# Moving one GpSimd operation of a layer norm behind a group of four row scatters

### What is the reference?

```python
x = _layernorm(x + attention(x))              # x1: 8192 tokens of 128
logits = einsum('sbh,eh->sbe', x, router_w)
expert = argmax(logits, axis=-1)              # one expert for each token
for e in range(8):
    mask = (expert == e)[..., None]
    xe = where(mask, x, 0.0)
    g, u = xe @ gate_w[e].T, xe @ up_w[e].T
    out = out + where(mask, (silu(g) * u) @ down_w[e].T, 0.0)
x = _layernorm(x + out)
```

### Which lines change?

On GpSimd, in the tail, the wait for ScalarE's `ln_ln` and the `pow` (`ln_r`) now come after the four scatters of window 13 instead of ahead of them. Nothing else is altered: the same instructions run with the same operands.

```diff
             if b.tail:
                 w0 = SORTED[w - 1] + 13
                 q_times_s(p, NCH - 1)
                 sort_to(w0, (NW - 3) * TW)
                 context(p)
+                sort_to((NW - 3) * TW, (NW - 2) * TW)
                 b.wait(act, "ln_ln", p)
                 mul("ln_r", p, rstd[:, :], rstd[:, :], minus_half[:, :].to_broadcast([P, TW]), ALU.pow)
-                sort_to((NW - 3) * TW, (NW - 2) * TW)
                 sort_to((NW - 2) * TW, (NW - 1) * TW)
                 sort_to((NW - 1) * TW, NW * TW)
```

### What does the profiler show before the change?

One profiled execution on the slowest core, in us unless ns is written; L12 is line 12 of the kernel. 1 busy time (PEld: TensorE's weight loads), 2 busy tenths in 40 slices (PEclk: granted clock), 3 DMA queues, 4 the chain that ended last, 5 costly groups with the idle time before them and its releaser, 6 DMA issues.

```text
span 785.4 us, 13851 instructions
## 1 busy us (share of the span) xinstructions
PE 659.5 (84%) x3513; PEld 502.7 (64%) x3513; DVE 632.3 (81%) x1701; ACT 415.3 (53%) x1313; POOL 601.7 (77%) x758
## 2 busy tenths in 40 slices
PE   8778699898989889999998978576689878999980
PEld 3445374755747556574654746465579778999980
DVE  3899999999999999999999999996953525666430
ACT  6736455656566546655556566233224335666651
POOL 2888797989999999999999999996733354444673
PEclk9879798989999999898999999788759989999996
DMA  6833233351433416333262432217254456677630
GB/s 172 198 95 97 65 101 87 80 151 53 128 102 89 129 54 148 92 100 96 83 155 64 116 91 74 71 37 268 67 176 150 148 179 203 230 239 235 212 116 5
DMA packets 135919, 97.28 MB, mean 124 GB/s; under 512 B 95630, under 2 KB 110225, under 8 KB 135714
## 3 DMA queue, kind: packets, MB, share of 16 engines
q1 hardware_dynamic: 130514, 87.55, 38.7%
q0 software_dynamic: 4320, 8.43, 3.3%
q10 hardware_dynamic: 1008, 0.43, 0.2%
HBM read 39.80 MB, written 31.43 MB: 91 GB/s over the span
## 4 chain that ended last, share of the span: by engine, by line
PE 33%; DVE 32%; POOL 17%; issue 7%; ACT 6%; DMA 1%; another core or an unknown queue 1%; DVEq 0%; ACTq 0%; POOLq 0%
PE banks L434 11%; DVE banks L1903 6%; PE banks L447 5%; DVE banks L1877 5%; DVE upd L1891 5%; POOL q_prod L1308 4%; DVE prod L1861 4%; DVE banks L1887 3%; DVE mix L1881 3%; PE banks L750 3%; POOL u L1308 2%; DVE upd L1872 2%; PE banks L674 2%; POOL solve L1308 2%; POOL x_sorted L346 2%
## 5 line engine op out<-in xcount | busy, mean ns | idle before, releaser
L1308 POOL TENSOR_TENSOR q_prod<-s_keep,q_gam 128x512 f32<-128x512 f32 x128 | 140.7, 1100 | 16.5 <-ACT s_keep L1006 9.0
L1006 ACT ACTIVATE s_keep<-banks 128x128 f32<-128x128 f32 x128 | 50.3, 393 | 170.1 <-DVE upd L1891 164.1
L750 PE MATMUL banks<-q_prod,ident 128*128 128x240 f32 (+1 forms) x496 | 113.7, 384 | 20.8 <-POOL q_prod L1308 20.7
L750 PEld LDWEIGHTS banks<-q_prod,ident 128*128 128x128 f32 x496 | 94.6, 195 | 41.2 <-POOL q_prod L1308 30.3
L434 PE MATMUL banks<-xs_t,w_tile 128*128 128x128 f32 x852 | 111.6, 282 | 8.6 <-issue 5.1
L543 POOL DMA_INDIRECT out<-rows_out,xs x71 | 70.1, 987 | 60.3 <-ACT rows_out L524 51.6
L1903 DVE TENSOR_REDUCE banks<-upd 128x128 f32<-128x640 f32 x128 | 105.7, 826 | 7.4 <-DVE upd L1891 0.5
L434 PEld LDWEIGHTS banks<-xs_t,w_tile 128*128 128x128 f32 x852 | 104.8, 198 | 10.3 <-issue 7.5
L578 DVE TENSOR_TENSOR hid<-banks,silu 128x384 f32<-128x384 f32 x71 | 39.6, 557 | 71.9 <-PE banks L434 39.6
L1877 DVE TENSOR_REDUCE banks<-prod 128x64 f32<-128x576 f32 x128 | 93.7, 732 | 0.0
L1861 DVE TENSOR_TENSOR prod<-banks,k_gam 128x512 f32<-128x512 f32 x128 | 88.3, 690 | 3.4
(11 more groups left out here) (224 smaller groups left out, 1481.1 us busy)
## 6 DMA issues: line engine op xcount, KB each, us to landing
w_tile<-gate_up_we SPq DMA_DIRECT2D x71, 352.0 KB
xs<-x_sorted SPq DMA_DIRECT2D x71, 64.5 KB, 1.9
x_ct<-in_x_ct SPq DMA_DIRECT2D x16, 256.0 KB, 2.9
k_dram<-kq_s SPq DMA_DIRECT2D x16, 256.0 KB, 2.9
q_dram<-kq_s SPq DMA_DIRECT2D x16, 256.0 KB, 3.8
out<-v_s SPq DMA_DIRECT2D x16, 256.0 KB, 2.6
out<-beta SPq DMA_DIRECT2D x16, 256.0 KB, 3.5
k_h<-k_dram SPq DMA_DIRECT2D x16, 256.0 KB, 3.3
```

Of the source, the lines that this page charges most:

```text
L750: i = mm(out, ident[:, :], q_prod[m][:, d, :, 1 - m:], start=(m == 0 and d == 0), stop=(d == DH - 1), skip_group_check=True)
L1308: b.step(label, win, lambda: tt(out, x, y, op))
```

### What were the times without the change?

| | |
|---|---|
| Median of 3 runs | 788.46 us |
| Profiled execution, its own time | 787.26 us |
| Profiled span | 785.4 us |
| TensorE busy | 659.5 us (84%) |
| VectorE busy | 632.3 us (81%) |
| ScalarE busy | 415.3 us (53%) |
| GpSimd busy | 601.7 us (77%) |
| TensorE clock granted, mean of the span | 0.909 |
| L434, gate and up matmuls of 71 expert tiles | 111.6 us, 12 matmuls a tile |
| L346, scatters into `x_sorted` | 64, 994 ns each |
| Chain that ended last, share of L434 | 11%, the largest |

### What was predicted before the run?

Short steps passing between engines, with expert tiles between them on TensorE, bound the tail; after about 650 us TensorE's tiles alone. 6.7 - 0.4 + 1.2 - 0.5 = 7.0 us gave 795.5 us, between 792.0 and 798.5 us.

### What happened to the run time?

The kernel now needs 0.81% more time.

The changed kernel takes 794.70 us (median of 7 runs, 794.16 to 798.99), against 789.39 us for the kernel before (7 runs, 787.26 to 791.46). The ratio is 1.0081, with a 95% interval of 1.0061 to 1.0100: slower by 6.4 us (4.8 to 7.9). The two medians alone lie 5.3 us apart, which is within that interval.

The account below looks back on a forecast made before the run.

Parts of the forecast that it names:

- Nothing is brought forward: GpSimd, tail: window 13's four scatters waited for their place, ready at 601.63 us, not for the pow, so start no earlier.
- 6.7 us later at the transposes: TensorE, window 15's transposes: they wait for the rows scaled after the late pow and begin at about 609.4 us, 6.7 us later.
- 0.4 us given back at ScalarE: ScalarE, behind the row scaling: 0.4 us of idle time there is given back, taken off the sum.
- The slower clock, 1.2 us: TensorE, after its idle time: it may come back at a lower clock, which adds 1.2 us.
- Stalls that shrink, 0.5 us off: Stalls at 613 to 618 us may shrink meanwhile; 0.5 us taken off.
- Later waits take the delay up: TensorE, tile 17's rows: the 4.62 us wait and 2.2 us idle absorb the delay, 788.5 us; chance within 0.3% 0.05.

### Why was the prediction right, and where its terms were off?

**The cause of the slowdown.** The changed kernel is 6.4 us slower (ratio 1.0081, 1.0061 to 1.0100) because GpSimd issues four scatters before it runs the `pow` that TensorE's queue is waiting for. TensorE stood idle for 6.12 us ahead of window 15's transposes, where it had no idle time before. The first expert tile behind the transposes (tile 5, counted from 0) started 6.35 us later, and the end came 6.54 us later, all counted from the last layer norm's `rstd<-var` on ScalarE. With only the wait for the place moved ahead of the `pow` TensorE idled 1.08 us, with two scatters as well 3.58 us, with four 6.12 us. This is a straight line with 1.26 us for each scatter. It is the idle time and the delay at tile 5 that follow this line; the run times scatter too much to show it (7.2 us slower, 4.4 to 10.1, with two scatters).

**Nothing is brought forward: right.** The prediction said that window 13's scatters would start no earlier, since their place was ready only after the old `pow`. The first scatter started 3.11 us behind `rstd<-var` both before (601.92 less 598.81) and after (600.88 less 597.77).

**6.7 us later at the transposes: right, within 0.4 us.** The transposes came 6.3 us later (10.22 us behind `rstd<-var`, against 3.93). The `pow` was forecast 8.0 us later and was 7.65 us later. The sum had carried over the 0.30 us that stand between two scatters, but the `pow` started 0.03 us after the last scatter.

**0.4 us given back at ScalarE: right, and paid again at once.** Before, 1.06 us passed from the transposes to tile 5, of which TensorE waited 0.35 us for ScalarE. After, that wait was gone, but the transposes ran slowly, and 1.12 us passed. With matmuls put into the wait, so that the clock stayed up, it was 0.54 us.

**The slower clock, 1.2 us: the mechanism was right, but its net size changed from profile to profile.** After the idle time the clock granted to TensorE over the next 4 us was 0.60, a mix of the levels 1.2 and 2.4 GHz; the transposes took 1.12 instead of 0.60 us, and tile 5's gates and up projections 2.49 instead of 1.58 us. Between tile 5 and tile 6 this cost 0.8 us (5.07 against 4.29 us). With matmuls put into the wait the same steps ran at a granted clock of 1.00 and took 4.09 us. The Trainium skill, in "TensorE: Matmul & The Clock Gate", Part 1, describes a clock gate that halves the rate of an array which has been idle; the trace agrees, with the transposes 1.9 times as long. In this pair of profiles the loss was given back, because the kernel before had a slow tile of its own a little later: tile 9 took 2.87 us after TensorE had idled 2.40 us, at a granted clock of 0.51 from 618.5 to 622 us, and after the change it took 1.58 us. These are the two tiles, before and after:

```profile
618.51 2.87 PE L434 MATMUL banks<-xs_t,w_tile 128*128 128x128 f32 x12 [2.40 <-issue]
```

```profile
624.06 1.58 PE L434 MATMUL banks<-xs_t,w_tile 128*128 128x128 f32 x12 [1.05 <-ACT silu L475]
```

And these are the averages over stretches, of the kernel before and then of the kernel after (stretch, length, busy us of PE, PEld, DVE, ACT, POOL with counts, granted clock, DMA share, GB/s):

```profile
618.50:622.00 3.50, 3.49 (x16) 3.50 (x17) 2.48 (x9) 0.81 (x4) 2.13 (x3) 0.51 0.17 57
```

```profile
608.00:612.00 4.00, 4.00 (x23) 4.00 (x23) 1.06 (x3) 2.32 (x9) 0.00 (x0) 0.60 0.00 0
620.00:624.00 4.00, 2.77 (x19) 2.35 (x19) 2.48 (x21) 1.24 (x6) 1.66 (x2) 1.00 0.42 158
```

That was luck of the pair. When both kernels were run and profiled once more, the idle time was again 6.12 us and the delay at tile 5 again 6.35 us, but the kernel before had no such slow tile there, and the changed kernel still ran at a granted clock of 0.50 five microseconds after its transposes began. From tile 5 to tile 6 it took 6.45 us, against 4.82 us. The delay was 7.9 us at tile 16 and 7.2 us at tile 60, so there the slow clock did add to the total.

**Stalls that shrink, 0.5 us off: mis-sized together with the clock.** In the first pair the delay was 6.35 us at tile 5, 7.1 us at tile 6, 7.6 us at tile 8 and 6.3 us at tile 10. From tile 5 on clock and stalls thus cancelled to within 0.3 us, where the prediction had 0.7 us left over. Its 7.0 us were 0.5 us over the 6.5 us of these traces; in the second pair the delay at tile 60 was 0.2 us over the prediction's. The sum is right to half a microsecond partly because such differences cancel. That the 795.5 us forecast came so close to the 794.70 us measured has a second reason: it was counted from 788.46 us, and in seven runs the kernel before took 789.39 us.

**Later waits take the delay up: rightly put aside.** The strongest way out was that a later wait of TensorE would absorb the delay: 4.62 us for the rows of tile 17. The wait was 4.35 us after the change and came 6.4 us later, counted from `rstd<-var`. SyncE's eleven weight loads stand ahead of those rows, and the last of them needs the buffer of tile 10. They ended 6.4 us later as well (32.07 us behind `rstd<-var`, against 25.70), right behind tile 10's up projection in both profiles. The late scatters could not have set this: the last one ended at 626.8 us, and the first of those rows was requested at 644.30 us. Behind about 650 us the prediction had TensorE's tiles alone set the pace. That holds from about 660 us on but for stalls: one of over 2 us in each profile of the first pair, and two in each of the second.

**What the prediction did not see: the sorted rows' side isn't free.** It carried the delay through TensorE alone and gave the late scatters of windows 14 and 15 no price. With the `pow` in its old place and eight extra small instructions on GpSimd that made only these scatters late, the kernel was 3.8 us slower (1.9 to 5.7), by a 5.03 us stall of ScalarE with TensorE stopped mid-tile, and not by rows that came too late. In the changed kernel the longest stall of this kind on ScalarE is 1.6 us in the first profile and 2.3 us in the second, and the full delay is there before those scatters start. So it isn't the main cause of this result. What causes the stall, and whether the lateness or the added instructions bring it about, stays open.

**Program order.** The idle time comes from order, not from missing data. With two expert tiles moved ahead of the transposes TensorE idled 0.80 instead of 6.12 us, and tile 60 came 3.9 us earlier than in the changed kernel; the rest was lost again behind the transposes, which then had fewer tiles to fill the gaps. That kernel was still 4.1 us slower than the one before (1.3 to 7.0), so it doesn't show that order alone accounts for the whole 6.4 us. The Trainium skill, in "PSUM — Partial Sum Buffer", section "Engine vs sequencer instructions", says that the queues of ScalarE, VectorE and GpSimdE are strictly first in, first out, and that matmuls stay in program order. The trace agrees on both: the `pow`, whose input was ready, stood for 7.7 us behind the wait for the place and four scatters, and ready expert tiles stood behind the transposes for 6.12 us.

### What carries over to other kernels?

When an instruction is moved on an engine that looks idle, don't ask whether that engine has time, but who waits for each of the two things that change places. Here a one-microsecond `pow` fed the fullest engine in its program order, and the scatters fed transfers that were read 18 us later, so the `pow` belonged first. Count a delay from a common instruction ahead of the change and follow it through a few marks to the end: that shows whether it is passed on, absorbed or doubled, even where whole executions differ by more than the effect. Do it in two pairs of profiles: here the delay at the first expert tile was the same in both to 0.01 us, and what the clock and the stalls added behind it was not.

### What did the runs show of the hardware?

- A scatter of 128 rows occupies GpSimd 0.96 us, with 0.30 us ahead of the next one, 1.26 us in all; a `pow` of 128x4 right behind one starts after 0.03 us.
- After the same 6.12 us of idle time the same matmuls ran at a granted clock of 0.50 until about 611 us in one profile (3 us behind the first transpose) and until about 622 us in another (6 us behind it). The stretch from tile 5 to tile 6 took 5.07 us in the one and 6.45 us in the other.
- The same code reaches its tail at different times: `rstd<-var` started between 597.77 and 605.63 us in profiles of kernels that don't differ ahead of their tail. The second pair of profiles (kernel before and changed kernel on one chip) has spans 12.3 us apart, 6.9 us of it from ahead of the tail.
- From tile 60 to the end the same code took 46.2 us in one profile and 49.4 us in another, with stalls of about 2 us in which ScalarE waited for something that the trace calls only "remote".
- A matmul of this kernel with 512 columns in f32 takes 0.87 us when many stand in a row: 13 of them took 11.32 us, and the trace shows each as two instructions (x26).
